# The hand-over between two layers of a graph network on eight cores: where the far rows' s_i dots, maxima and weight splits run

**Profile.** How to read it: one execution, slowest core, us unless ns; L and a number is a source line. 1 busy time by engine, 2 the same in 40 slices (tenths; PEclk the granted TensorE clock), 3 DMA queues, 4 the chain that set the end, 5 groups by cost and what they waited for, 6 DMA issues and landing times. The chain is left out here.

```text
span 357.2 us, 5340 instructions; the slowest of 8 cores (352.7 to 357.2 us)
## 1 busy us (share of the span) xinstructions
PE 314.1 (88%) x1778; PEld 219.1 (61%) x1778; DVE 274.6 (77%) x729; ACT 220.9 (62%) x360; POOL 203.8 (57%) x322
## 2 busy tenths in 40 slices
PE   2459999899897889989989788998999799899996
PEld 0437888367376667846737666773684576354485
DVE  5889998779899689868989968976956746936521
ACT  3697596593672377689367236777919435845832
POOL 2327583457937559757793746979978864600000
PEclk9999999899999699999999969999999899999999
DMA  7999601501110000025111000200420000000101
GB/s 201 292 262 213 207 2 50 187 0 18 49 56 0 0 0 3 0 61 166 28 52 53 0 0 13 106 1 0 138 100 1 1 2 1 0 2 0 59 2 59
DMA packets 11437, 21.28 MB, mean 60 GB/s; under 512 B 1425, under 2 KB 8081, under 8 KB 11282
## 3 DMA queue, kind: packets, MB, share of 16 engines
q1 hardware_dynamic: 11120, 20.88, 20.2%
q10 hardware_dynamic: 290, 0.07, 0.1%
HBM read 19.89 MB, written 1.05 MB: 59 GB/s over the span
## 5 line engine op out<-in xcount | busy, mean ns | idle before, releaser
L1262 PE MATMUL agg<-X,prob 128*128 128x257 f32 x288 | 74.6, 414 | 5.5 <-ACT prob L993 4.3
L1326 PE MATMUL ff<-w2s,prob 128*128 128x256 f16 x576 | 66.1, 275 | 3.1 <-DVE prob L623 3.1
L1262 PEld LDWEIGHTS agg<-X,prob 128*128 128x128 f32 x288 | 58.0, 208 | 17.1 <-ACT prob L993 8.5
L351 POOL TENSOR_TENSOR prob<-prob,nbr_t 128x512 f32<-128x512 f32 x43 | 53.0, 1254 | 22.7 <-DVE prob L568 22.7
L1326 PEld LDWEIGHTS ff<-w2s,prob 128*128 128x128 f16 x576 | 56.5, 99 | 11.4 <-DVE prob L623 3.9
L1302 PE MATMUL work<-inT,w1s 128*128 128x512 f16 x192 | 47.3, 387 | 7.8 <-DVE prob L623 5.3
L993 ACT ACTIVATE prob<-prob,s 128x512 f32<-128x512 f32 x48 | 33.7, 719 | 20.1 <-POOL prob L351 19.9
L323 POOL TENSOR_TENSOR var_e<-mv,eps_row 128x1 f32<-128x1 f32 (+1 forms) x66 | 15.7, 238 | 53.4 <-DVE mv L654 22.8
L1302 PE MATMUL agg<-inT,w1s 128*128 128x512 f16 x192 | 44.7, 383 | 0.0
L937 ACT ACTIVATE h<-h,shift,rstd 128x256 f32<-128x256 f32 x48 | 27.6, 597 | 27.0 <-POOL shift L332 19.5
L324 POOL TENSOR_TENSOR rstd<-var_e,neg_half 128x1 f32<-128x1 f32 (+1 forms) x66 | 38.4, 582 | 5.2
(11 more groups left out here) (148 smaller groups left out, 554.3 us busy)
## 6 DMA issues: line engine op xcount, KB each, us to landing
chunk<-in_w SPq DMA_DIRECT2D x20, 512.0 KB, 4.8
prob<-in_adj SPq DMA_DIRECT2D x8, 512.0 KB, 13.7
row_s<-in_rows SPq DMA_DIRECT2D x1, 1536.0 KB, 24.4
h<-in_x SPq DMA_DIRECT2D x2, 512.0 KB, 4.7
nbr<-in_x SPq DMA_DIRECT2D x2, 512.0 KB, 3.9
attn_row<-in_attn_rows SPq DMA_DIRECT2D x1, 512.0 KB, 23.5
out<-nbr_t SPq DMA_DIRECT2D x2, 256.0 KB, 2.1
out<-nbr_t SPq DMA_DIRECT2D x4, 128.0 KB, 1.9
```

Source lines behind the costliest of these rows:

```text
L351: pool.tensor_tensor(prob[:, 1 - half, t], prob[:, 1 - half, t], nbr_t[:, t, half * U:(half + 1) * U], ALU.subtract)\
L1262: ins = pe.matmul(sum_bank[half][r][:, 0:D + 1], prob[:, 1 - half, t, r * P:(r + 1) * P], X[:, t, :], start=(t == 0 or bool(near) and t == ...
L1326: ins = pe.matmul(ff[r % 2][:, 0:D], hid[:, k, i, r * P:(r + 1) * P], w2s[:, slot, j, k], start=(k == 0 and i + j == 0), stop=(k == KH - 1 ...
```

**Starting point.**

| what | value |
|---|---|
| median of 3 runs | 355.75 us (355.67 to 367.06) |
| the profiled execution | 359.02 us, span of its slowest core 357.2 us |
| other cores of it | 352.7 to 353.4 us |
| busy share of the span | PE 88%, PEld 61%, DVE 77%, ACT 62%, POOL 57% |
| granted TensorE clock, mean of the core | 0.971 |
| hand-over from layer 1 to 2 in the trace | about 195 to 223 us |

**Task.**

```python
# per core: x is 1024 x 256, adj is 1024 x 1024
x1 = layernorm(x)
for l in range(3):
    si, sj = x1 @ attn_w[l, :256], x1 @ attn_w[l, 256:]
    scores = si[:, None] + sj[None, :] + attn_b[l]
    scores = where(scores >= 0, scores, 0.2 * scores)
    attn = softmax(where(mask, scores, -inf))          # mask = adj + eye > 0
    h = layernorm(x1 + attn @ x1, g1[l], beta1[l])
    ff = gelu(h @ W1[l] + b1[l]) @ W2[l] + b2[l]       # 256 -> 1024 -> 256
    x1 = layernorm(h + ff, g2[l], beta2[l])
x = x + x1
# then layernorm, an attention product, two experts' FFN, a last product and gelu, added to x
```

**Modification.** The s_i dots (`attn_row[:, l + 1, 0]`) of the far rows leave `second_stats`; two are done behind the first full guard, two behind score tile 5, and their columns are then made by VectorE instead of ScalarE. The far rows' normalised rows are written to X, so that h keeps what the late dots read. The far s_j rows are transposed in two pairs around the aggregates of tile 1, score tile 3 is made ahead of the far maxima, mask and exp of tile 1 come earlier. The late near-half maxima read an s_j row transposed a second time into PSUM, in place of a copy in SBUF by ScalarE. In layer 0 four multiplications and the doubling of the betas go from VectorE to GpSimd, and two of four weight splits are made later. The lines of declarations are left out of the diff.

```diff
@@ -365,18 +366,31 @@
                 pool.wait_ge(z_ready, u * UR + r + 1)
-                ins = pool.tensor_tensor(X[:, t, 0:D], h[:, t], row_s[:, l, 2], ALU.mult)
+                ins = pool.tensor_tensor(X[:, t, 0:D], X[:, t, 0:D] if half and l < L - 1 else h[:, t], row_s[:, l, 2], ALU.mult)
                 if l < L - 1:
+            def weight_rows():
+                pool.wait_ge(rows_in, 2 * 16)
+                for i in range(L):
+                    step(pool.tensor_tensor(row_s[:, i, 1], row_s[:, i, 1], b2_rows_in[:, i], ALU.add))
+                pool.wait_ge(later_rows_in, 16)
+                pool.wait_ge(k_dots_done, 1)
+                for i in range(1, L):
+                    pool.tensor_tensor(attn_row[:, i], attn_row[:, i], row_s[:, i - 1, 2].unsqueeze(1).to_broadcast([P, 2, D]), ALU.mult)\
+                        .then_inc(rows_scaled, 1)
             def residual(u, r):
                 pool.wait_ge(x_ready, u * UR + r + 1)
+                if half:
+                    pool.wait_ge(far_dots_done, l + 1)
                 if u == r == 0:
@@ -411,15 +425,16 @@
                     power(0, UR + r, UR + r + 1, B * UR + r + 1)
+                    if l == 0 and r == 1:
+                        weight_rows()
                     if l == L - 1 and r % 2:
                 if l == 0:
-                    pool.wait_ge(rows_in, 2 * 16)
-                    for i in range(L):
-                        step(pool.tensor_tensor(row_s[:, i, 1], row_s[:, i, 1], b2_rows_in[:, i], ALU.add))
+                    pool.tensor_tensor(row_s[:, 0:L - 1, 3], row_s[:, 0:L - 1, 3], row_s[:, 0:L - 1, 3], ALU.add)\
+                        .then_inc(betas_doubled, 1)
                 for r in range(UR):
@@ -429,8 +444,8 @@
                         residual(A, r)
-                    for do, r in ((second_power, 0), (mask, 0), (second_power, 1), (affine, 0), (second_power, 2), (mask, 1),
-                                  (second_power, 3), (mask, 2), (affine, 1), (affine, 2), (mask, 3)):
+                    for do, r in ((second_power, 0), (mask, 0), (mask, 1), (second_power, 1), (affine, 0), (second_power, 2), (affine, 1),
+                                  (second_power, 3), (mask, 2), (mask, 3), (affine, 2)):
                         do(B + 1 if do is mask else B, r)
@@ -510,11 +525,11 @@
                     dve.wait_ge(nbr_ready, it + 1)
-                copied = it in LATE_ROWS[l] and half == 0
-                if copied:
-                    dve.wait_ge(s_copied, l + 1)
+                again = it in LATE_ROWS[l] and half == 0
+                if again:
+                    dve.wait_ge(s_again, l + 1)
                 dve.wait_ge(s_done, l * HALVES + half + 1)
-                s_row = first_s[:, half] if copied else s_bank[half][:, 0:U]
+                s_row = (h_bank if again else s_bank[half])[:, 0:U]
                 if half:
@@ -652,7 +667,12 @@
                 dve.bn_aggr(mv[:, 1, t], stats[:, 1, t]).then_inc(var_ready[1], 1)
-                if l + 1 < L:
+                if l + 1 < L and half:
+                    need(steps[0])
+                    dve.wait_ge(var_ready[1], u * UR + r + 1)
+                    dve.scalar_tensor_tensor(s_mid[:, t, 1:2], neg_sum[:, l + 1, 1:2], mv[:, 1, t, 0:1], s_raw[:, t, 1:2], ALU.mult, ALU.add)\
+                        .then_inc(dots_done, 1)
+                elif l + 1 < L:
                     reduce(h[:, t], attn_row[:, l + 1, 0], ALU.mult, ALU.add, 0.0, s_raw[:, t, 0:1])
@@ -671,8 +691,22 @@
                 dve.wait_ge(rstd_ready[1], n)
-                dve.scalar_tensor_tensor(s_ij[:, t], s_mid[:, t], rstd[:, 1, t:t + 1], zero_row[:, 0:2], ALU.mult, ALU.add)\
-                    .then_inc(s_ready, 1)
+                dve.tensor_tensor(s_ij[:, t, 1:2], s_mid[:, t, 1:2], rstd[:, 1, t:t + 1], ALU.mult).then_inc(s_ready, 1)
+            def far_dot(l, r):
+                t = UR + r
+                reduce(h[:, t], attn_row[:, l + 1, 0], ALU.mult, ALU.add, 0.0, s_raw[:, t, 0:1])
+            def far_guard_columns(l):
+                far = slice(UR, NT)
+                need(steps[0])
+                dve.scalar_tensor_tensor(s_mid[:, far, 0], mv[:, 1, far, 0], neg_sum[:, l + 1, 0:1], s_raw[:, far, 0], ALU.mult, ALU.add)\
+                    .then_inc(far_dots_done, 1)
+                dve.wait_ge(far_dots_done, l + 1)
+                need(step(dve.tensor_tensor(s_ij[:, far, 0], s_mid[:, far, 0], rstd[:, 1, far], ALU.mult)))
+                step(dve.scalar_tensor_tensor(c8[:, far], s_ij[:, far, 0], attn_bias[:, l + 1:l + 2], rise_row[:, far], ALU.add, ALU.mult))
@@ -725,21 +759,15 @@
                     need(steps[0])
-                    step(dve.tensor_tensor(attn_bias[:, 1:L], attn_bias[:, 1:L], k_dot[:, 1:L, 0], ALU.add))
-                if part == 1:
-                    for i in range(1, L):
-                        for w in range(2):
-                            step(dve.tensor_tensor(attn_row[:, i, w], attn_row[:, i, w], row_s[:, i - 1, 2], ALU.mult))
-                    dve.tensor_tensor(row_s[:, 0:L - 1, 3], row_s[:, 0:L - 1, 3], row_s[:, 0:L - 1, 3], ALU.add)\
-                        .then_inc(betas_doubled, 1)
+                    dve.tensor_tensor(attn_bias[:, 1:L], attn_bias[:, 1:L], k_dot[:, 1:L, 0], ALU.add).then_inc(k_dots_done, 1)
                 if part == 2:
-                    need(steps[0])
+                    dve.wait_ge(rows_scaled, L - 1)
+                    dve.wait_ge(k_dots_done, 1)
                     step(dve.tensor_reduce(neg_sum[:, 1:L], attn_row[:, 1:L], mybir.AxisListType.X, ALU.add))
                     need(step(dve.tensor_scalar(neg_sum[:, 1:L], neg_sum[:, 1:L], -1.0, None, ALU.mult)))
-                    need(step(dve.tensor_scalar(attn_bias8[:, 1:L], attn_bias[:, 1:L], 1.0 - SLOPE, None, ALU.mult)))
@@ -811,14 +839,19 @@
                     late = LATE_ROWS[l]
+                    scores(A, UR - 1)
                     for it in range(UR):
                     guard(A)
-                    scores(A, UR - 1)
+                    far_dot(l - 1, 0)
+                    far_dot(l - 1, 1)
+                    scores(A, UR)
                     row_max(l, 1, UR)
-                    scores(A, UR)
+                    scores(A, UR + 1)
+                    far_dot(l - 1, 2)
+                    far_dot(l - 1, 3)
+                    far_guard_columns(l - 1)
                     row_max(l, 1, UR + 1)
-                    scores(A, UR + 1)
                     for it in late:
@@ -838,9 +871,8 @@
                 if l == 0:
-                    score_rows(1)
-                    for _ in range(4):
-                        split_low(next(chunks))
+                    split_low(next(chunks))
+                    split_low(next(chunks))
                 if 0 < l < L - 1:
@@ -848,14 +880,18 @@
                 first_sums(B, (2, 3))
+                if l == 0:
+                    split_low(next(chunks))
                 first_shift(B, 2)
                         split_low(next(chunks))
-                    elif l == 0 and k in (2, 3):
-                        score_rows(k)
+                    elif l == 0 and k == 1:
+                        split_low(next(chunks))
+                    elif l == 0 and k in (3, 5):
+                        score_rows((k + 1) // 2)
                 turned_low(B, 0)
@@ -950,15 +986,6 @@
-            def copy_s(l, half):
-                if l == 0:
-                    act.wait_ge(guard_ready, 1)
-                else:
-                    act.wait_ge(ff_moved, (l * HALVES - 1) * UR + 1)
-                act.activation(first_s[:, half], s_bank[half][:, 0:U], ACT.Copy).then_inc(s_copied, 1)
             def copy_h(u):
@@ -970,9 +997,7 @@
                 act.activation(s8[:, UR:NT], s_ij[:, UR:NT, 1], ACT.Copy, scale=1.0 - SLOPE)
-                act.activation(s2[:, UR:NT], s_ij[:, UR:NT, 1], ACT.Copy, scale=SLOPE)
-                act.activation(c8[:, UR:NT], s_ij[:, UR:NT, 0], ACT.Identity, scale=1.0 - SLOPE, bias=attn_bias8[:, l:l + 1])\
-                    .then_inc(cols_ready, 1)
+                act.activation(s2[:, UR:NT], s_ij[:, UR:NT, 1], ACT.Copy, scale=SLOPE).then_inc(cols_ready, 1)
@@ -999,9 +1024,10 @@
                 t = u % HALVES * UR + r
-                if u < GNN - HALVES:
+                near = u % HALVES == 0
+                if u < GNN - HALVES and near:
                     act.wait_ge(dots_done, u * UR + r + 1)
-                normalise(1, u * UR + r + 1, h[:, t], h[:, t], t, z_ready)
+                normalise(1, u * UR + r + 1, h[:, t] if near or u >= GNN - HALVES else X[:, t, 0:D], h[:, t], t, z_ready)
@@ -1089,23 +1115,21 @@
             neighbours(UR)
-            copy_s(0, 0)
             for l in range(L):
                 if l:
+                    exps(A, UR - 1)
                     make_factor(l)
                 else:
-                    exps(A, UR - 1)
+                    for r in range(UR):
+                        move_near(l, r)
```

(36 more changed lines are left out.)

**Outcome.** Change in run time: +0.89%.

The changed kernel took 359.57 us (median of 5 runs, 359.48 to 371.56), beside 357.07 us for the kernel before (355.67 to 367.06). The ratio, from which disturbed runs are left out, is 1.0089, 95% interval 1.0064 to 1.0114: slower by about 3.2 us, inside 2%. Forecast were 351.2 us and a range up to 354.6 us. The profiled execution of the changed kernel has a span of 357.7 us on its slowest core.

A forecast was written before the change was run, and what follows sets the result against it. VectorE was taken to bound the hand-overs, TensorE behind it. Gains of 3.6 us for both hand-overs and 1.5 us in layer 0, 5.1 off 355.75, less half a microsecond, gave 351.2 us; 8 in 10 between 347.6 and 354.6 us.

The forecast's parts named there:

- VectorE sets the pace at the hand-over: Hand-over between layers: VectorE was taken to set the pace, with TensorE standing behind it.
- Score tile 4 starts 3.2 us earlier: Hand-over: tile 1 runs inside TensorE's 2.59 us wait, so score tile 4 starts at about 211.0 instead of 214.2 us.
- 1.4 us net are given back to VectorE's new work: Each hand-over: maximum 0.75, two late dots 0.85, far columns some 0.9 us, less about 1.1 us from faster late maxima.
- the two dots: Hand-over, VectorE: two of the four late dots were to cost 0.85 us with their reads.
- The maxima and the columns: Hand-over, VectorE: late maxima no longer reading both operands from SBUF return about 1.1 us; far columns cost some 0.9 us.
- The four dots taken out ahead bring little: Far rows ahead of the guard: removing four dots, 0.38 us each, gains little, as the next step waits for GpSimd's rstd.
- Layer 0 brings about 1.5 us: Layer 0's first product waits 1.57 us behind two splits and five small VectorE operations; removing these brings about 1.5 us.
- The way to the other side: GpSimd's tile 1 mask delays far rows, late work outweighs the wait: 0.8 us lost per hand-over, 0.5 in layer 0; 357.8 us.

**Why the prediction of 351.2 us was wrong.**

**The main cause.** The changed kernel took 359.57 us beside 357.07 us (ratio 1.0089), because two s_i dots and the three small operations that make the far columns were put between the first (near half) and the second (far half) full broadcast of G and H, where VectorE works without a pause and GpSimd masks beside it. With only these five operations moved ahead of score tile 4, into VectorE's wait, the kernel took 353.4 us, 6.2 us less than the change as it is and 1.2% less than the kernel before; the stretch between the broadcasts, 8.81 us before, fell from 11.35 and 11.20 us to 8.95 and 8.34 us (hand-over to layer 1 and to layer 2, medians of the cores). With GpSimd's masks of score tiles 4 and 5 cut to one column instead, it fell to 9.95 and 9.66 us: 1.4 and 1.5 us of the 2.5 and 2.4 us are time in which VectorE is held by GpSimd; the rest, 1.1 and 0.9 us, is about the added work in its quiet length (two dots 0.70, columns 0.72, a maximum 0.67 us, less 1.29 us by which the late maxima became shorter). The prediction had 3.2 us won and 1.4 us given back in each hand-over; it was 1.9 and 0.4 us won, 2.5 and 2.4 us given back.

**VectorE sets the pace at the hand-over: right up to the second broadcast.** TensorE waits 2.52 us for VectorE's H ahead of it in the changed kernel (core 1), against 0.42 us before (core 5):

```profile
221.63 0.65 PE L1228 MATMUL ff<-ident,H 128*128 128x128 f32 x4 [0.42 <-DVE H L536]
```

The first broadcast also hangs on TensorE's clock and on the exp of tile 2, as the next step shows.

**"Score tile 4 starts 3.2 us earlier": this step failed.** The prediction read the wait of VectorE ahead of score tile 4 as time that tile 1 of TensorE, moved into an idle stretch, would give back. From the broadcast of the near guard to the first full one 1.9 us were won at the first hand-over and 0.4 us at the second (medians of the cores), and VectorE still waits 2.08 us ahead of score tile 4 on core 1 and 0.63 us on core 6. Three things stood against it. The 6.26 us for tiles 1 and 2 were read from the slowest core alone, core 5; on core 0 of the same execution they took 3.71 us at the same place:

```profile
204.84 0.32 PE L1211 MATMUL work<-ident,s_ij 128*128 128x128 f32 x1 [2.59 <-DVE s_ij L674]
205.00 3.71 PE L1262 MATMUL agg<-X,prob 128*128 128x257 f32 x16
208.65 0.65 PE L1228 MATMUL ff<-ident,H 128*128 128x128 f32 x4
```

On a core at full clock there was hardly anything to win: its first full broadcast came 17.9 us after the near one in the kernel before, and 17.6 to 17.8 us in the changed one. Second, the low clock did not go away: in the changed kernel tile 2 waits 1.62 us for its exp behind other short pauses, and takes 3.55 us at a granted clock of 0.57 (near 1.2 of 2.4 GHz) on core 1; on core 6, behind the same waits, it takes 2.00 us at 1.00. Third, the last s_j column came hardly sooner (13.6 us behind the near broadcast on core 1, 13.8 us before on core 5). Beside two masks in a row on GpSimd the second far row's s_j dot took 1.12 us instead of 0.40 us (VectorE and GpSimd of core 1):

```profile
199.54 1.12 DVE L499 CUSTOM_DVE_ANT_0 junk<-h,attn_row 128x256 bf16<-128x256 f32 x1
198.11 2.27 POOL L352 TENSOR_TENSOR prob<-prob,nbr_t 128x512 f32<-128x512 f32 x2
```

This uses up what the s_i dot taken out of that row had saved, and the next two rows wait 0.34 us each for rstd (0.18 us before). Neither could be repaired by itself: with tile 1's mask put back behind the second row's rstd the kernel took 359.25 us, and with the broadcast sent ahead of tile 2 359.78 us, where TensorE idled 3.64 us and tile 2 took 3.63 us on core 5.

**"1.4 us net are given back to VectorE's new work": mis-sized.** The net was 2.5 and 2.4 us between the broadcasts. Score tile 4 to score tile 7 on VectorE grew from 7.34 us (214.16 to 221.50, core 5 before) to 9.54 us (213.45 to 222.99, core 1 changed); score tile 7 before and changed:

```profile
221.50 0.75 DVE L568 SCALAR_TENSOR_TENSOR prob<-ff,s,hT_rest 128x512 f32<-128x512 f32 x1
222.99 0.74 DVE L583 SCALAR_TENSOR_TENSOR prob<-ff,s,hT_rest 128x512 f32<-128x512 f32 x1
```

The growth is the maximum of tile 4 0.67, the two dots 2.09, the columns 0.72 us, less 1.29 us for the late maxima. The maxima and the columns were forecast well (1.1 and 0.9 us); the two dots, put at 0.85 us, as in an empty stretch, are the term that was mis-sized. The prediction had itself named GpSimd beside VectorE as the reason for the slow maxima, and did not ask what it does to the dots. With GpSimd's masks of tiles 4 and 5 cut to one column, and VectorE's program untouched, the dots took 0.35 us each, and the kernel 356.04 us. This fits what the Trainium skill says in "SBUF — State Buffer", section "Who interferes with whom": a VectorE instruction with two SBUF inputs contends with a GpSimd one that reads SBUF, and the port pair that they share is an exclusive lock, where the order of issue decides who blocks. The trace agrees: GpSimd's operations start first (215.40 and 215.99 us, the dots 215.45 and 216.25 us), and the dots end at 216.25 and 217.54 us, 0.21 us after GpSimd's 216.04 and 217.33 us, while maxima and scores with one input in PSUM keep their 0.75 us.

**"The four dots taken out ahead bring little": right, if 1.0 us in two hand-overs is little.** With the far rows' s_i dots back in the steps of their rows, the first broadcast came 0.7 and 0.3 us later. The kernel took 359.5 us, no better than the change, as the far columns left between the broadcasts then ran beside GpSimd's work: 1.9 us for three operations of four columns.

**"Layer 0 brings about 1.5 us": this step failed too.** The wait of 1.57 us ahead of layer 0's first product is gone, but one of 2.36 us stands ahead of the fifth, behind a low half that VectorE makes after the far rows' shifts. Those wait for GpSimd's rstd, and GpSimd now has 4.7 us of weight rows in front of it (core 1):

```profile
60.22 2.16 POOL L380 TENSOR_TENSOR row_s<-row_s,near_sum 128x256 f32<-128x256 f32 x3
62.46 2.49 POOL L384 TENSOR_TENSOR attn_row<-attn_row,row_s 128x512 f32<-128x512 f32 x2
```

One of the two splits made later stands there too: it takes 2.09 us on VectorE (from 63.95 us), and GpSimd's first operation towards rstd 1.17 us beside it, 0.19 us elsewhere. Which of the two sets the wait was not tested. From the first to the second turn of h in layer 0 it is 16.4 us on three cores and 17.9 to 18.1 us on five, in the kernel before 16.6 us on five and 17.7 us on three. With the multiplications and splits of layer 0 alone put back as they were the kernel took 358.53 us. Ahead of the first turn the mean core did win 1.4 us, but not by these: with them put back the first turn stood at 56.0 us, in the changed kernel at 56.3 us, in the kernel before at 57.6 us. Which part of the change brings this was not tested.

**The way to the other side** that the prediction named, masks that delay the rows and late work that outweighs the wait (0.8 us lost in each hand-over), was the one taken, and it was priced too low: from the near broadcast to the second full one the mean core lost 1.0 and 2.0 us. Of its two parts the late work is the one that the runs bear out; with tile 1's mask put back the kernel was no faster.

**What to carry to other kernels.**

A wait that a change opens or leaves is worth filling completely before anything is put behind it: here the place of the same five operations alone made about 5 us. Cost a VectorE operation that reads only SBUF by what GpSimd does at that moment, not by its length in a quiet stretch; an operation on four columns was held here for 1.08 us, nearly a whole mask. And read a wait on several cores before its length goes into a sum: what the slowest core shows may be a low TensorE clock that the others don't have.

**What was not expected of the hardware.**

- Operations of VectorE on four columns took 0.61 and 1.08 us beside GpSimd's multiplication and mask, and 0.22 and 0.16 us without them.
- The same products at the same place took 3.71, 5.33 or 6.26 us for two tiles on three cores of one execution, behind the same wait of 2.59 us; the low clock strikes some cores and not others.
- Starting the broadcast sooner made one long pause of TensorE out of two short ones. In the profiled execution tile 2 of core 5 ran at half speed behind it (3.63 us), and most of what the broadcast had won was lost behind it.
